# First attention of a two-layer language model: three small transfers per head group issued by SyncE instead of GpSimd

## The chip, the cores and the metric

The kernel runs on one core of one Trainium2 chip. The metric is the device time of one execution in microseconds (us), lower is better. The engines are named as the profile names them: PE (TensorE), DVE (VectorE), ACT (ScalarE), POOL (GpSimd) and SP (SyncE). SP and POOL start transfers; SPq and POOLq are their queues as the profile sees them.

## The reference, cut to what matters

Four sequences of 1024 tokens pass through an embedding, a causal attention, a mixture of 8 experts, a second attention with a time bias, and a mixture of 32 experts. The change lies in the first attention:

```
def _L0_attn_ref(x, Wq, Wk, Wv, Wo):          # x (4, 1024, 256), 16 heads of 16
    q, k, v = (proj(Wq), proj(Wk), proj(Wv))
    q = _apply_rope(q, cos, sin)
    k = _apply_rope(k, cos, sin)
    scores = einsum('bhqd,bhkd->bhqk', q, k) * scale
    scores = where(causal, scores, -inf)
    attn = softmax(scores, axis=-1)
    out = einsum('bhqk,bhkd->bhqd', attn, v)
    out = out.transpose(0, 2, 1, 3).reshape(Bv, Sv, D_MODEL)
    return einsum('bsd,ed->bse', out, Wo)
```

## The kernel before, in words

`attention(nc, t, a, layer)` is built twice; layer 0 is the causal one. Its 64 heads (4 sequences by 16) are taken in `NG` = 16 groups of four. A group `g` goes through 12 steps `(r, kt)`: r is the half of the 1024 queries, kt a block of 128 keys, 4 steps for r = 0 and 8 for r = 1. In a step, for each of the four heads:

- PE computes scores by blocks, keys on partitions (`scores`, L1008), ACT takes the exponential into `attn_prob` (L1094), POOL zeroes the part above the diagonal where the block crosses it (`clear_above`, L1147: the four steps kt = 0 to 3 of r = 0 and kt = 4 to 7 of r = 1), and PE multiplies with V (`times_v`, L1036). V has a column of ones, so row 16 of each head's 32 rows in the accumulator holds the sum of the exponentials.
- ACT moves the accumulator to `oT` after each half (`move`, L1084). It does so one step into the next half, so the second half of group g - 1 is moved in the first step of group g.

The row maxima come from separate work that fills the time between: PE computes scores of the next group, queries on partitions (`pe_max`, L769, into the two banks `attn_ps_aux`), DVE adds the mask and takes the maximum (L788), and when a group is complete, PE turns the maxima (L776), DVE copies them out (L800), and SP stores them with two small transfers as extra rows of the next group's Q (`store_max`, L750). The order of this work between the scores is a list, `order`, made ahead by costs; DVE and PE both follow it, and so it fixes which operations stand ahead of each other on an engine.

The softmax is divided at the end of a group. For group g - 1, during group g:

1. fold (`fold_sums`, L804): a transfer takes the four rows of sums out of `oT` and lays them over 128 partitions, 32 values each (16 KB);
2. DVE inverts them (L1109), at step 4 of group g in its order;
3. store (`store_inverse`, L807): the inverses go to a row buffer in DRAM (16 KB);
4. spread (`spread_inverse`, L812): four transfers bring each head's row back over 16 partitions (64 KB each);
5. DVE multiplies `oT` by them (`dve_norm`, L817), at step 8. After each even group from 2 on, and once after the last group, PE applies the output projection (`pe_out`, L827) and DVE adds it to the residual (L845).

POOL issues the fold after its masks of step 2 (`FOLD_AT`), the store after those of step 5 and the spread after those of step 6; since steps 4 to 7 have no masks, the fold has the masks of kt = 3 behind it and the others have nothing behind them until kt = 4 of r = 1. Each waits for its semaphore in POOL's order: `acc_moved` for the fold, `inverted` for the store, `stored` for the spread.

SP runs through the groups with this loop. The loads of Q and K (twelve transfers of 128 KB, `load_qk`, L738) are for group g + 2, that of V (512 KB, `load_v`, L744) for group g + 1; V's buffer is free when the products of group g - 1 are done.

```
                for g in range(NG):
                    far, near = g + 2, g + 1
                    if far < NG:
                        if g >= 2:
                            sp.wait_ge(scores_full, (g - 1) * NU)
                        load_qk(sp, far, qk_in[far % G])
                    if near < NG:
                        if g >= 1:
                            sp.wait_ge(pv_done, g * NS)
                        load_v(sp, near, v_in[near % G])
```

After that the loop waits for the turn of group g + 1 and issues `store_max`.

Of the kernel before, what the change touches and what calls it, by code (L numbers as in the profile page):

```python
# [22 lines left out]
P = 128  # L23
B, S, D = 4, 1024, 256
TILES = B * S // P
DT = D // P
HEADS, HD = 16, 16
# [647 lines left out]
def attention(nc, t, a, layer):  # L675
# [5 lines left out]
    causal = layer == 0  # L681
    KS = PROD + ROW_MAX + (0 if causal else BIAS_ROWS)
    G = HEADS // GH
    with ExitStack() as own:
# [114 lines left out]
        def dve_turn(dve, g, r, bank, aux_free):  # L799
            dve.tensor_copy(negmT[:, g % 2, r, :], bank[0:2 * NM, 0:P // 2].bitcast(BF16)).then_inc(aux_free, 1)  # L800

        def fold_sums(pool, g, sem):

            pool.dma_start(fold[:], oT[HD:P:32, g % 2, :].rearrange("j (k q) -> j k q", k=32)).then_inc(sem, 16)  # L804

        def store_inverse(pool, sem):
            pool.dma_start(inverse_dram.rearrange("j (k q) -> (j k) q", k=32), fold[:]).then_inc(sem, 16)  # L807

        def spread_inverse(pool, sem):

            for j in range(GH):
                pool.dma_start(rsum[32 * j:32 * j + HD, :], inverse_dram[j:j + 1, :].to_broadcast([HD, S])  # L812
                               ).then_inc(sem, 16)
        SPREAD = 16 * GH

# [129 lines left out]
        with phase(nc, *names, "fixed_in", "masks_ready", "made", "cleared", "aux_full", "aux_free", "negm_ready",  # L945
# [5 lines left out]
             pv_done, acc_moved, folded, inverted, stored, spread, normed, rows_out, stats_ready, chain_sem) = sems[NS_IN:]  # L951
            FIXED_IN = 16 * G * (1 if causal else 2)

            @block.sync
            def _(sp):
                load_qk(sp, 0, qk_in[0])
                load_v(sp, 0, v_in[0])
                load_qk(sp, 1, qk_in[1])

                every = lambda src, rows: src.rearrange("r (o s) -> r o s", o=1).to_broadcast([rows, GH, S])  # L960
                for g in range(G):
                    sp.dma_start(kst[g][PROD:KS, :, :], every(t.key_dram[0:KS - PROD, :], KS - PROD)
                                 ).then_inc(fixed_in, 16)
                    if not causal:
                        sp.dma_start(qst[g][PROD + ROW_MAX:KS, :, :], every(t.far_dram, BIAS_ROWS)
                                     ).then_inc(fixed_in, 16)
                sp.wait_ge(aux_free, aux_no["turn", 0, 0] + 1)
                store_max(sp, 0, 0, m_in[0][0])
# [11 lines that stand above are left out]
                    if not causal and g % 2 == 0 and g:  # L980
                        for i in range(4):
                            sp.wait_ge(aux_free, aux_no["out", g // 2 - 1, i] + 1)
                            store_rows(sp, g // 2 - 1, i, rows_out)
                    if g == 0 and TURNS == 2:
                        sp.wait_ge(aux_free, aux_no["turn", 0, 1] + 1)
                        store_max(sp, 0, 1, m_in[1][0])
                    for r in range(TURNS if near < NG else 0):
                        sp.wait_ge(aux_free, aux_no["turn", near, r] + 1)
                        store_max(sp, near, r, m_in[r][near % G])
                if not causal:  # L990
                    for i in range(4):
                        sp.wait_ge(aux_free, aux_no["out", NG // 2 - 1, i] + 1)
                        store_rows(sp, NG // 2 - 1, i, rows_out)
                    sp.wait_ge(rows_out, 16 * 8 * (NG // 2))
# [138 lines left out]
            def _(pool):  # L1133
# [13 lines left out]
                    pool.affine_select(out=cols, in_=cols, compare_op=ALU.is_ge, fill=0.0, base=0, pattern=[[1, P]],  # L1147
                                       channel_multiplier=-1).then_inc(masked, 1)

                def fold_of(g):  # L1150
                    pool.wait_ge(acc_moved, 2 * (g + 1))
                    if g:
                        pool.wait_ge(spread, SPREAD * g)
                    fold_sums(pool, g, folded)

                def store_of(g):
                    pool.wait_ge(inverted, g + 1)
                    store_inverse(pool, stored)

                def spread_of(g):  # L1160
                    pool.wait_ge(stored, 16 * (g + 1))
                    if g:
                        pool.wait_ge(normed, g)
                    spread_inverse(pool, spread)

                for s, (g, r, kt) in enumerate(places):
                    if crossed(r, kt):
                        for u in range(UNITS):
                            clear_above(s * UNITS + u, kt)
                    if g and s % NS == FOLD_AT[layer]:  # L1170
                        fold_of(g - 1)
                    if g and s % NS == STORE_AT[layer]:
                        store_of(g - 1)
                    if g and s % NS == SPREAD_AT[layer]:
                        spread_of(g - 1)
                fold_of(NG - 1)
                store_of(NG - 1)
                spread_of(NG - 1)
                pool.wait_ge(spread, SPREAD * NG)


def expert_buffers(nc, held, layer, m):
# [750 lines left out]
```

## Time and profile before

| what | value |
|---|---|
| median of 3 runs | 2882.76 us (2880.83 to 2883.08) |
| profiled execution, its own time | 2889.28 us |
| its span, first to last instruction | 2887.5 us |
| first attention | about 299 to 900 us of the span |
| busy in the whole span | PE 79%, DVE 56%, ACT 44%, POOL 22% |
| transfers of the fold | 32 of 16 KB, in both attentions |
| transfers of the store | 32 of 16 KB |
| transfers of the spread | 128 of 64 KB |
| granted clock of TensorE, mean | 0.876 |

A row of time has the start in us, the time taken, the engine, the line, the operation, what it writes and reads, how often it ran back to back, and in brackets the idle time of the engine before it with what ended it. An entry of waits has the engine and line that waited, what it waited for, the total in us, the number of times and the longest. The time from an issue to the landing is given per line of the program: smallest, median, largest.

### The profile page before, as it was taken

What the parts mean: (1) busy time and instruction counts of PE and PEld (TensorE: products, weight loads), DVE (VectorE), ACT (ScalarE), POOL (GpSimd) and SP (SyncE); (2) the same over time, 40 slices, a digit from 0 to 9 for tenths busy, and PEclk for the clock granted to TensorE, in tenths of its full rate; (3) what the DMA queues carried; (4) which work ended last, traced back from release to release, by engine and by line L of the source; (5) the groups of instructions that cost most, each with busy time, mean ns of one, the idle gap of its engine ahead of it and who ended that gap; (6) DMA issues with size and microseconds to landing.
All of it is one profiled execution on the core that took longest, in us unless ns stands there. A gap on an engine that the chain in (4) does not pass through costs nothing. (4 is left out here: it accounts for less than half of the span.)

```text
span 2887.5 us, 75227 instructions
## 1 busy us (share of the span) xinstructions
PE 2288.2 (79%) x29867; PEld 1516.4 (53%) x29867; DVE 1612.8 (56%) x3766; ACT 1272.9 (44%) x2743; POOL 645.0 (22%) x1060
## 2 busy tenths in 40 slices
PE   4673888888885269999995667999999999983384
PEld 3341344434434269999994332566566665643353
DVE  4595777777753401111113657888777878824743
ACT  0242555555562023333331343666666766760032
POOL 7552233333331711111110000000000000001543
PEclk6786899999996579999997787999999999995587
DMA  4247444444401332342223375242332422205455
GB/s 122 73 146 154 65 69 69 69 69 67 67 21 23 115 108 96 96 154 94 96 93 118 98 219 88 36 73 44 54 59 45 68 47 44 48 15 131 111 165 190
DMA packets 217189, 254.02 MB, mean 88 GB/s; under 512 B 39037, under 2 KB 167373, under 8 KB 216710
## 3 DMA queue, kind: packets, MB, share of 16 engines
q1 hardware_dynamic: 173190, 168.80, 28.3%
q0 software_dynamic: 19776, 44.22, 5.1%
q10 hardware_dynamic: 23872, 36.19, 4.0%
q8 instruction: 237, 3.88, 0.6%
q14 instruction: 114, 0.93, 0.1%
HBM read 276.06 MB, written 87.74 MB: 126 GB/s over the span
## 5 line engine op out<-in xcount | busy, mean ns | idle before, releaser
L1094 ACT ACTIVATE attn_prob<-attn_ps_scores_and_out 128x512 f32<-128x512 f32 (+3 forms) x1792 | 873.7, 556 | 586.7 <-PE attn_ps_scores_and_out L1008 337.4
L788 DVE CUSTOM_DVE_ANT_0 attn_junk<-attn_ps_aux,all_bias_strip 128x1024 bf16<-128x1024 f32 x512 | 610.0, 1222 | 133.2 <-PE attn_ps_aux L769 129.6
L769 PE MATMUL attn_ps_aux<-attn_k_rows,attn_q_rows 96*32 96x512 bf16 (+3 forms) x7168 | 546.1, 374 | 119.6 <-DMA attn_k_rows<-qk_parts 73.4
L1008 PE MATMUL attn_ps_scores_and_out<-attn_q_rows,attn_k_rows 122*32 122x512 bf16 (+4 forms) x7168 | 585.9, 363 | 30.9 <-ACT attn_prob L1094 14.4
L788 DVE CUSTOM_DVE_ANT_0 attn_junk<-attn_ps_aux,attn_mask 128x896 bf16<-128x896 f32 (+7 forms) x512 | 361.4, 752 | 92.6 <-PE attn_ps_aux L769 90.3
L769 PEld LDWEIGHTS attn_ps_aux<-attn_k_rows,attn_q_rows 96*32 96x32 bf16 x7168 | 206.7, 99 | 334.6 <-DVE attn_mx L788 135.5
L1008 PEld LDWEIGHTS attn_ps_scores_and_out<-attn_q_rows,attn_k_rows 122*32 122x32 bf16 (+1 forms) x7168 | 221.5, 97 | 224.6 <-ACT attn_prob L1094 82.1
L1629 ACT ACTIVATE experts_hidden<-experts_ps_hidden,kept_b 128x128 f32<-128x128 f32 x568 | 162.7, 368 | 347.1 <-PE experts_ps_hidden L1582 347.1
L1045 PE MATMUL attn_ps_scores_and_out<-attn_prob,attn_v 128*32 128x256 f32 x4096 | 278.6, 382 | 8.7 <-issue 7.9
L1582 PEld LDWEIGHTS experts_ps_hidden<-experts_xT_tile,experts_w 128*128 128x128 f32 x2272 | 267.5, 194 | 8.1 <-DMA experts_w<-L_ffn_W 4.5
L1582 PE MATMUL experts_ps_hidden<-experts_xT_tile,experts_w 128*128 128x128 f32 x2272 | 267.9, 277 | 4.1 <-DMA experts_w<-L_ffn_W 4.1
L1593 PE MATMUL experts_ps_y<-experts_w,experts_hidden 128*128 128x256 f32 x1136 | 256.9, 379 | 0.0
L1147 POOL TENSOR_SCALAR_AFFINE_SELECT attn_prob<-attn_prob 128x128 f32<-128x128 f32 x512 | 157.7, 321 | 332.3 <-ACT attn_prob L1094 325.1
L1593 PEld LDWEIGHTS experts_ps_y<-experts_w,experts_hidden 128*128 128x128 f32 x1136 | 210.3, 190 | 25.7
L1015 PE MATMUL attn_ps_scores_and_out<-all_bias_near,all_eye_by_part 96*32 96x256 bf16 (+2 forms) x2560 | 186.6, 248 | 4.1 <-issue 4.1
L1638 DVE COPY experts_xT_tile<-experts_ps_x 128x256 f32<-128x256 f32 x71 | 30.1, 425 | 282.5 <-PE experts_ps_x L1570 282.5
L1045 PEld LDWEIGHTS attn_ps_scores_and_out<-attn_prob,attn_v 128*32 128x32 f32 x4096 | 140.0, 110 | 81.8 <-issue 18.8
L804 POOL DMA_DIRECT2D attn_sums_folded<-attn_oT x32 | 23.1, 723 | 707.3 <-ACT attn_oT L1084 703.9
L1036 PE MATMUL attn_ps_scores_and_out<-attn_prob,attn_v 128*32 128x512 f32 (+3 forms) x1536 | 168.4, 509 | 11.2 <-POOL attn_prob L1147 3.9
L1665 POOL DMA_INDIRECT y_rows<-experts_y_tile,experts_target_row x71 | 69.0, 972 | 457.8 <-DVE experts_y_tile L1655 451.2
L1655 DVE TENSOR_TENSOR experts_y_tile<-experts_ps_y,kept_b 128x256 f32<-128x256 f32 x71 | 30.1, 425 | 222.1 <-PE experts_ps_y L1593 222.1
L1482 POOL DMA_INDIRECT x_rows<-route_rows,route_pos_i x96 | 98.9, 1030 | 127.6 <-DVE route_pos_i L1408 99.5
(236 smaller groups left out, 2403.9 us busy)
## 6 DMA issues: line engine op xcount, KB each, us to landing
experts_w<-L_ffn_W ACTq DMA_DIRECT2D x142, 1024.0 KB
qk_parts<-proj_part SPq DMA_DIRECT2D x192, 128.0 KB, 2.4
attn_q_rows<-qk_parts SPq DMA_DIRECT2D x192, 128.0 KB, 4.4
attn_k_rows<-qk_parts SPq DMA_DIRECT2D x192, 128.0 KB, 7.2
v_rows<-proj_v_stage SPq DMA_DIRECT2D x16, 1024.0 KB, 5.2
attn_v<-v_rows SPq DMA_DIRECT2D x32, 512.0 KB, 9.4
combine_y_rows<-y_rows SPq DMA_DIRECT2D x24, 512.0 KB, 8.6
experts_x_tile<-x_rows SPq DMA_DIRECT2D x71, 128.5 KB, 2.1
```

The source lines that it names most:

```text
L769: mm = pe.matmul(cols[c:c + CG, h, k0:k1], qst[g % G][0:PROD, j + h, q:q + CG], kst[g % G][0:PROD, j + h, k0:k1], start=True, stop=True)
L788: ins = dve.tensor_tensor_reduce(junk[:, n % 4, h * w:(h + 1) * w], cols[:, h, 0:w], added, 1.0, NEG, ALU.add, ALU.max, mx[:, g % 2, c + h ...
L1008: mm = pe.matmul(bank[c:c + CG], kst[g % G][0:KS, j, kt * P + c:kt * P + c + CG], qst[g % G][0:KS, j, q0:q1], start=True, stop=True)
L1015: mm = pe.matmul(bank[c:c + CG, c0 - q0:c1 - q0], t.eyes[:], t.near[:, c // CG, c0 - o:c1 - o], start=False, stop=True, skip_group_check=True)
L1036: mm = pe.matmul(acc[32 * j:32 * j + 32, at:512], v[:, g % 2, kt, 32 * j:32 * j + 32], prob[:, (n + j) % PROB_SLOTS, at:512], start=first, ...
L1045: mm = pe.matmul(acc[32 * w:32 * w + 32, k * 256:(k + 1) * 256], v[:, g % 2, kt, 32 * j:32 * j + 32], by_w[:, w], start=(first and k == 0) ...
L1094: act.activation(prob[:, n % PROB_SLOTS, at:512], psS[:, n % S_SLOTS, at:512], ACT.Exp).then_inc(probs_ready, 1)
L1147: pool.affine_select(out=cols, in_=cols, compare_op=ALU.is_ge, fill=0.0, base=0, pattern=[[1, P]], channel_multiplier=-1).then_inc(masked, 1)
L1482: pool.indirect_dma_start(t.x_rows[layer], off, xk[k][:, part, j, :], None).then_inc(scattered, 16)
L1582: mm = pe.matmul(psH[:, i % 2, ft * P:ft * P + P], w1[:, i % NW, dt, ft * P:ft * P + P], xT[:, i % 2, dt, :], start=(dt == 0), stop=(dt == ...
L1593: mm = pe.matmul(psY[:, i % 2, 0:D], hT[:, i % 2, ft, :], w2[:, i % NW, ft, :], start=(ft == 0), stop=(ft == FT - 1))
L1629: act.activation(hT[:, i % 2, ft, :], psH[:, i % 2, ft * P:(ft + 1) * P], ACT.Gelu_apprx_tanh, bias=x.b1[:, bass.ds(e * FT + ft, 1)]).then ...
```

## The change

In the first attention (`causal`) the fold, the store and the spread are issued by SP. They stand in its loop in group g for group g - 1, behind Q, K and V and ahead of `store_max`; those of the last group follow the loop. POOL keeps its masks only. The second attention stays as it was.

```
+            def fold_of(eng, g):
+                eng.wait_ge(acc_moved, 2 * (g + 1))
+                if g:
+                    eng.wait_ge(spread, SPREAD * g)
+                fold_sums(eng, g, folded)
+
+            def store_of(eng, g):
+                eng.wait_ge(inverted, g + 1)
+                store_inverse(eng, stored)
+
+            def spread_of(eng, g):
+                eng.wait_ge(stored, 16 * (g + 1))
+                if g:
+                    eng.wait_ge(normed, g)
+                spread_inverse(eng, spread)
...
+                    if causal and g:
+                        fold_of(sp, g - 1)
+                        store_of(sp, g - 1)
+                        spread_of(sp, g - 1)
                     for r in range(TURNS if near < NG else 0):
                         sp.wait_ge(aux_free, aux_no["turn", near, r] + 1)
                         store_max(sp, near, r, m_in[r][near % G])
-                if not causal:
+                if causal:
+                    fold_of(sp, NG - 1)
+                    store_of(sp, NG - 1)
+                    spread_of(sp, NG - 1)
+                    sp.wait_ge(spread, SPREAD * NG)
+                else:
...
-                    if g and s % NS == FOLD_AT[layer]:
-                        fold_of(g - 1)
-                    if g and s % NS == STORE_AT[layer]:
-                        store_of(g - 1)
-                    if g and s % NS == SPREAD_AT[layer]:
-                        spread_of(g - 1)
-                fold_of(NG - 1)
-                store_of(NG - 1)
-                spread_of(NG - 1)
-                pool.wait_ge(spread, SPREAD * NG)
+                    if not causal and g and s % NS == FOLD_AT[layer]:
+                        fold_of(pool, g - 1)
+                    if not causal and g and s % NS == STORE_AT[layer]:
+                        store_of(pool, g - 1)
+                    if not causal and g and s % NS == SPREAD_AT[layer]:
+                        spread_of(pool, g - 1)
+                if not causal:
+                    fold_of(pool, NG - 1)
+                    store_of(pool, NG - 1)
+                    spread_of(pool, NG - 1)
+                    pool.wait_ge(spread, SPREAD * NG)
```

SP's order in the first attention before, from the row maxima of group 2 to those of group 3. The names are the line, the transfer's target and source, and its shape; `attn_negmT` holds the turned row maxima.

```order
L750 DMA attn_q_rows<-attn_negmT 1x32x128 x2
L738 DMA attn_q_rows<-qk_parts 16x4x1024 x6
L738 DMA attn_k_rows<-qk_parts 16x4x1024 x6
L744 DMA attn_v<-v_rows 128x8x128
L750 DMA attn_q_rows<-attn_negmT 1x32x128 x2
```

The same place now:

```order
L750 DMA attn_q_rows<-attn_negmT 1x32x128 x2
L738 DMA attn_q_rows<-qk_parts 16x4x1024 x6
L738 DMA attn_k_rows<-qk_parts 16x4x1024 x6
L744 DMA attn_v<-v_rows 128x8x128
L804 DMA attn_sums_folded<-attn_oT 128x1x32
L807 DMA attn_one_over_sums_rows<-attn_sums_folded 128x32
L812 DMA attn_one_over_sums<-attn_one_over_sums_rows 16x1024 x4
L750 DMA attn_q_rows<-attn_negmT 1x32x128 x2
```

Six transfers stand between V and the next row maxima; nothing else on SP moved.

POOL's order at the beginning of the first attention before; `attn_prob` holds the exponentials that the masks work on:

```order
L1147 AFFINE_SELECT attn_prob<-attn_prob 128x128 x44
L804 DMA attn_sums_folded<-attn_oT 128x1x32
L1147 AFFINE_SELECT attn_prob<-attn_prob 128x128 x4
L807 DMA attn_one_over_sums_rows<-attn_sums_folded 128x32
L812 DMA attn_one_over_sums<-attn_one_over_sums_rows 16x1024 x4
L1147 AFFINE_SELECT attn_prob<-attn_prob 128x128 x28
```

POOL's whole order in the first attention now:

```order
L1157 UNCONDITIONAL_BRANCH
L1161 MEMSET attn_mask 128x1024
L1163 AFFINE_SELECT attn_mask<-attn_mask 128x128
L1172 AFFINE_SELECT attn_prob<-attn_prob 128x128 x512
L66 UNCONDITIONAL_BRANCH
```

The masks follow each other with no wait but for ACT's blocks. The orders of PE, DVE and ACT are the same as before.

## Rows read from the trace of the kernel before

**Rows 1.** Stretch table, first attention: stretch, length, busy time (instructions) per engine, clock, transfers.

```profile
299.00:899.75 600.75, 500.36 (x8502) 234.85 (x8494) 403.15 (x1115) 340.57 (x800) 209.43 (x608) 0.95 0.38 60
```

**Rows 2.** Waits, 300 to 900 us: who, for what, total us, times, longest.

```profile
PEld attn_ps_aux L769 <- DVE attn_mx L788: 78.3, 120, 3.9
DVE attn_sums_folded L1109 <- DMA attn_sums_folded<-attn_oT: 58.8, 16, 11.6
PE attn_ps_aux L769 <- DVE attn_mx L788: 31.3, 39, 3.0
```

**Rows 3.** Waits, 857 to 890 us (the last two groups).

```profile
DVE attn_sums_folded L1109 <- DMA attn_sums_folded<-attn_oT: 22.3, 2, 11.6
```

**Rows 4.** Order of time on SP, from the loads in group 2 to the next row maxima.

```profile
366.70 2.77 SPq L738 DMA_DIRECT2D attn_k_rows<-qk_parts  x6
369.52 0.43 SPq L744 DMA_DIRECT2D attn_v<-v_rows  x1
400.47 1.14 SPq L750 DMA_DIRECT2D attn_q_rows<-attn_negmT  x2
```

**Rows 5.** Line L744, 369 to 370 us: V's landing in group 2.

```profile
DMA to landing us min/median/max: 9.5/9.5/9.5
```

**Rows 6.** Order of time in group 2: ACT's move, fold, inversion, spread.

```profile
368.45 0.62 ACT L1084 ACTIVATE attn_oT<-attn_ps_scores_and_out 128x512 f32<-128x512 f32 x1
...
373.94 0.73 POOL L804 DMA_DIRECT2D attn_sums_folded<-attn_oT  x1 [0.25 <-issue]
...
379.30 0.35 DVE L1109 RECIPROCAL attn_sums_folded<-attn_sums_folded 128x32 f32<-128x32 f32 x1 [3.58 <-DMA attn_sums_folded<-attn_oT]
...
381.95 1.94 POOL L812 DMA_DIRECT2D attn_one_over_sums<-attn_one_over_sums_rows  x4 [1.43 <-DMA attn_one_over_sums_rows<-attn_sums_folded]
```

**Rows 7.** The same for groups 4 and 11: V's issue and landing, inversion.

```profile
440.31 0.43 SPq L744 DMA_DIRECT2D attn_v<-v_rows  x1
...
DMA to landing us min/median/max: 10.5/10.5/10.5
...
452.12 0.35 DVE L1109 RECIPROCAL attn_sums_folded<-attn_sums_folded 128x32 f32<-128x32 f32 x1 [4.82 <-DMA attn_sums_folded<-attn_oT]
...
706.14 0.43 SPq L744 DMA_DIRECT2D attn_v<-v_rows  x1
...
DMA to landing us min/median/max: 7.7/7.7/7.7
...
715.51 0.35 DVE L1109 RECIPROCAL attn_sums_folded<-attn_sums_folded 128x32 f32<-128x32 f32 x1 [1.29 <-DMA attn_sums_folded<-attn_oT]
```

**Rows 8.** Order of time in the chain behind the last group.

```profile
876.43 0.60 ACT L1084 ACTIVATE attn_oT<-attn_ps_scores_and_out 128x512 f32<-128x512 f32 x1 [0.91 <-PE attn_ps_scores_and_out L1036]
...
877.32 0.72 POOL L804 DMA_DIRECT2D attn_sums_folded<-attn_oT  x1 [1.44 <-ACT attn_oT L1084]
...
879.75 0.35 DVE L1109 RECIPROCAL attn_sums_folded<-attn_sums_folded 128x32 f32<-128x32 f32 x1 [10.73 <-DMA attn_sums_folded<-attn_oT]
...
882.37 1.96 POOL L812 DMA_DIRECT2D attn_one_over_sums<-attn_one_over_sums_rows  x4 [1.42 <-DMA attn_one_over_sums_rows<-attn_sums_folded]
...
886.30 1.23 DVE L817 TENSOR_TENSOR attn_on<-attn_oT,attn_one_over_sums 128x1024 f32<-128x1024 f32 x1 [6.20 <-DMA attn_one_over_sums<-attn_one_over_sums_rows]
```

**Rows 9.** PE in group 15: products behind the masks of kt = 3 and kt = 7.

```profile
859.70 0.43 PE L1036 MATMUL attn_ps_scores_and_out<-attn_prob,attn_v 128*32 128x128 f32 x8 [0.50 <-POOL attn_prob L1147]
...
875.93 0.43 PE L1036 MATMUL attn_ps_scores_and_out<-attn_prob,attn_v 128*32 128x128 f32 x8 [0.76 <-POOL attn_prob L1147]
```

**Rows 10.** Issue to landing: row stores (L861), first Q loads (L738, 257 us), V alone (812 us).

```profile
DMA to landing us min/median/max: 1.9/2.1/3.4
...
DMA to landing us min/median/max: 2.9/3.5/4.1
...
DMA to landing us min/median/max: 3.8/3.8/3.8
```

**Rows 11.** Waits of PE for DVE, 375 to 382 us and 713.5 to 718 us.

```profile
PE attn_ps_aux L769 <- DVE attn_mx L788: 1.9, 2, 1.6
...
PEld attn_ps_aux L769 <- DVE attn_mx L788: 0.2, 1, 0.2
```

More of the change, by code:

```diff
@@ L800, in dve_turn, with fold_sums, store_inverse, spread_inverse @@
             dve.tensor_copy(negmT[:, g % 2, r, :], bank[0:2 * NM, 0:P // 2].bitcast(BF16)).then_inc(aux_free, 1)
[L802 to L809, printed above, removed]
+        def fold_sums(eng, g, sem):
+            eng.dma_start(fold[:], oT[HD:P:32, g % 2, :].rearrange("j (k q) -> j k q", k=32)).then_inc(sem, 16)
+        def store_inverse(eng, sem):
+            eng.dma_start(inverse_dram.rearrange("j (k q) -> (j k) q", k=32), fold[:]).then_inc(sem, 16)
+        def spread_inverse(eng, sem):
             for j in range(GH):
-                pool.dma_start(rsum[32 * j:32 * j + HD, :], inverse_dram[j:j + 1, :].to_broadcast([HD, S])
+                eng.dma_start(rsum[32 * j:32 * j + HD, :], inverse_dram[j:j + 1, :].to_broadcast([HD, S])
                                ).then_inc(sem, 16)
@@ L1148, in clear_above @@
                                        channel_multiplier=-1).then_inc(masked, 1)
[L1150 to L1164, printed above, removed]
                 for s, (g, r, kt) in enumerate(places):
```

## The prediction

> **What bounds the kernel now.** I read the page for the size of the first attention, the stretch table for its balance, the waits for who stands still, and then the order of time around one group. The first attention takes some 600 of 2887.5 us and no engine is full in it: PE is busy 500.4 us, DVE 403.2, ACT 340.6, POOL 209.4 [rows 1]. PE and DVE hand banks of `aux` to each other, so either can hold up the other. The waits show where they slip: DVE waits 58.8 us in 16 waits for the fold to land, PE 31.3 us and its weight loads 78.3 us for DVE's maxima [rows 2].
>
> Of the 16 fold waits, two with 22.3 us belong to the last two groups, where DVE has no maxima left to do [rows 3]. The other 14 share 58.8 - 22.3 = 36.5 us. In group 2, SyncE issues twelve Q/K loads, the last six from 366.70, and V at 369.52 [rows 4]. V lands 9.5 us after its issue, at 379.0 [rows 5]. The sums are ready at 368.45 + 0.62 = 369.07, POOL reaches the fold only at 373.94, and DVE, idle for 3.58 us, inverts at 379.30 [rows 6]: 5.4 us behind the fold's issue, but 0.3 us behind V's landing. The same happens elsewhere: group 4 inverts at 452.12, V landed at 440.31 + 10.5 = 450.8; group 11 inverts at 715.51, V landed at 706.14 + 7.7 = 713.8 [rows 7]. With nothing else under way the same fold is there 2.4 us after its issue (877.32 to 879.75) [rows 8]. So what ends DVE's wait is mostly **not POOL's late issue but the loads that the fold shares the transfer engines with**. A fold on POOL's own queue did not get ahead of SyncE's loads.
>
> **The change, part by part.** Per group one fold, one store and four spread transfers leave POOL's order and enter SyncE's, behind V and ahead of the next row maxima; 96 transfers in all. No byte, operation of DVE, PE or ACT, or count of transfers changes.
>
> *POOL's side.* POOL loses 16 issues of the fold at 0.72, 16 sets of spreads at 1.94, the stores between them, and its waits [rows 6, 8]. Does anybody wait for that? The masks of kt = 3 stand behind the fold, and PE waits 0.50 us for them; but for the masks of kt = 7, with no transfer ahead of them, it waits 0.76 us [rows 9]. That wait is the mask's own time, so I cost this at 0. What covers it is ACT, which hands over the blocks no faster. Bounds: 15 × 0.5 = 7.5 us gained if the row misleads, nothing lost.
>
> *SyncE's side.* Six more issues a group. Behind them stand the next row maxima, which PE's scores need. POOL's spread is issued by 383.89 in group 2 [rows 6], SyncE's next row maxima go at 400.47 [rows 4]: 16.6 us of slack, cost 0; if a shorter group had 10 us less, still 0. V is ahead of the fold in the order and its issue does not move: 0.
>
> *The fold's landing in the 14 groups.* It is now issued at about 370.0 in group 2 instead of 373.94, directly behind V. I call d its landing after V's. The trace has no small transfer right behind V on this queue. Lower end: it overtakes, 2.4 us after issue [rows 8]. Upper end: it starts only when V has landed, d = 2.4. Nearest rows: now, on another queue, the inversion comes 0.3, 1.3 and 1.7 us after V [rows 5 to 7]. The data is 16 KB behind V's 512 KB, which alone takes 3.8 us with its latency [rows 10]; I take the smallest gap seen, **d = 0.3**, as the fold will have been waiting in the ring, not on its way.
> - Seven groups are of the long kind (1, 2, 4, 6, 8, 10, 12), where DVE waits 3 to 5 us (3.58 and 4.82 in groups 2 and 4 [rows 6, 7]) and PE stands still with it: 1.6 us at its longest in group 2 [rows 11]. Groups 2 and 4 would invert at 379.3 and 451.1: 0 and 1.0 us earlier, mean 0.5. PE is waiting, so I pass it on whole: 7 × 0.5 = 3.5 us.
> - Seven are of the short kind (3, 5, 7, 9, 11, 13, 14). Group 11 would invert when DVE comes, at 714.22, 1.29 us earlier [rows 7]. PE waits for DVE there 0.2 us only, in its weight loads [rows 11], so I pass on a quarter: 7 × 1.29 × 0.25 = 2.3 us; bounds none and all of it, 9.0.
>
> A rule of the Trainium skill speaks against the change here (DMA: Bandwidth & Descriptors, Queues, rings and completion order): each transfer engine takes turns between the queues that have work. By it the fold would have turns of its own on POOL's queue and would lose them behind V, and the sum would be a loss, as in rival 3. In groups 2, 4 and 11 the trace does not agree: the fold landed after V every time.
>
> *The exposed chain at the end.* From the last move of ACT, 876.43 + 0.60, to the normalization at 886.30 are 9.3 us in which the path waits for these three hops [rows 8]. On SyncE, small transfers out of SBUF land after 1.9 to 2.1 us, and one that reads DRAM after 2.9 at best [rows 10]. Fold: 2.1 against 2.7 from ACT's end to the inversion, saves 0.6. Store: 2.1 against 2.3 from the end of the inversion (880.10) to the first spread (882.37), saves 0.2. Spread: four issues of 0.43 (as V has [rows 4]) put the last 1.3 us behind the first; with 2.9 that is 4.2 against 3.9, costs 0.3, and with 2.1 it is 3.4, saves 0.5. I take 0.8 us saved; ends: 1.5 saved, 1 lost. Group 15's chain is earlier too, but PE's output needs the last group with it: 0.
>
> **Sum:** 3.5 + 2.3 + 0.8 = 6.6 us. The profiled execution takes 2889.28 us (span 2887.5), which becomes 2882.7; the median of the runs shown, 2882.76, lies 6.5 us below it, and becomes **2876.2 us**. What DVE waits for next is then V's landing, that is the twelve loads ahead of it.
>
> **Rivals.**
> 1. *The gain stays off the path* (chance 0.22). DVE inverts earlier and PE, busy 83% of the stretch, is no sooner done; only the chain's 0.8 and up to 3 us of the long groups are left: 2879 to 2883, call it 2880. For it: PE's balance [rows 1]. Against it: PE's stalls in groups 2 and 4.
> 2. *The fold overtakes* (0.13). Issued at 370.0 it would land at 372.4, before DVE comes at 375.72 (379.30 less 3.58): all 36.5 us of waits go. PE was idle 1.6 of DVE's 3.6 us in group 2 [rows 11]; at that share 16 us, with the chain 17: 2866. Against it: on POOL's queue it could not overtake.
> 3. *Slower* (0.20): **the fold crawls behind V.** Its source is four partitions, cut into 128 pieces of 128 bytes, and all stand behind V's in SyncE's ring. At d = 1.5 the long groups invert 0.7 us later than now on average, 7 × 0.7 = 4.9 us, the short ones about as now, and the chain gains nothing: +5, **2888**. At d = 2.4 it is 7 × 1.6 + 7 × 0.9 × 0.5 = 14: 2897. The balance tips near d = 1.0. For it: the gap is already 1.3 and 1.7 us in two of the three groups read. Against it: 0.3 in group 2.
>    The Trainium skill (same page, Why a DMA increments its semaphore by 16 and not by 1) states that a transfer runs on as many engines as divide the outermost lengths of both sides; here that would be four of sixteen, which feeds this rival.
> 4. *The change does nothing it says* is out: the issue order shows the move. That SyncE's waits make its row maxima late has the 16.6 us of slack against it and is left in rival 3's chance.
>
> **How the numbers follow.** Forecast 0.45, rivals 0.22, 0.13 and 0.20. 0.2% of this kernel is 5.8 us, about what a measurement can tell from no change. The forecast passes it if its sum holds, not if half the passing-on fails: 0.32 over, 0.13 under. Faster: 0.32 + 0.13 = 0.45. Same: 0.13 + 0.22 = 0.35. Slower: 0.20. The range reaches from below rival 2 to just above rival 3 at d = 1.5: 2862 to 2890; its far end at 2897 and a gain of all 36.5 us stay outside.
>
> **What would show it.** Right: folds issued some 4 us earlier on SPq; the inversion 0.2 to 0.5 us behind V's landing; the 14 waits fall from 36.5 to some 24 to 28 us; the wait of PE for POOL's masks stays; the end chain 8 to 9 us. Wrong: inversions a microsecond or more behind V (rival 3), or folds that land before V (rival 2); PE's waits for DVE unchanged with shorter fold waits (rival 1); later row maxima.

## The result, and the profile after

| | before | after |
|---|---|---|
| median of four executions | 2882.92 us (2880.83 to 2886.3) | 2856.7 us (2850.1 to 2862.26) |
| ratio, 95% interval | | 0.9907 (0.9883 to 0.9931) |
| profiled execution, its span | 2889.28, 2887.5 us | 2862.26, 2860.5 us |
| granted TensorE clock, whole span | 0.876 | 0.882 |

The change saves 26.2 us, four times the 6.6 us forecast, and its median lies below the range of 2862 to 2890 us. The same kernel measured a second time gave 0.9951 (change_again, below), some 14 us, which is twice the forecast and would lie inside the range. So the size of the gain is less sure than the first interval alone says.

The stretch table of the changed kernel, in the columns of [rows 1]:

```profile
299.00:900.00 601.00, 504.90 (x8576) 249.15 (x8577) 410.72 (x1143) 347.28 (x808) 158.45 (x522) 0.95 0.38 62
```

POOL gave up 51 us of its 209 us, the others fitted a little more work into the same time. Take the first attention from DVE's first memset of `one_over_sums` (257.39 us before, 258.02 after) to the start of its last normalization (886.30 [rows 8], 863.22): 628.9 us before, 605.2 after. **23.7 us are gained there**; the profiled executions differ by 27.0 us in all. The rest of the kernel, which no kernel of this study edits, took 2250 to 2273 us in the 14 profiled executions, so one execution's total is a coarse measure, and I compare attentions. These vary too: the changed kernel's took 605.2 us in one profiled execution and 610.5 us in another.

The waits of the changed kernel from 300 to 890 us, to hold against [rows 2]:

```profile
PEld attn_ps_aux L769 <- DVE attn_mx L788: 69.3, 124, 1.6
DVE attn_sums_folded L1134 <- DMA attn_sums_folded<-attn_oT: 40.1, 10, 16.3
...
PE attn_ps_aux L769 <- DVE attn_mx L788: 22.0, 37, 1.2
PEld attn_ps_scores_and_out L1061 <- POOL attn_prob L1172: 22.8, 84, 1.1
PE attn_ps_scores_and_out L1061 <- POOL attn_prob L1172: 2.8, 12, 0.8
```

The waits for the fold are 10 instead of 16. Two of these, 6.21 and 16.34 us, belong to the last two groups; the 14 groups that the prediction spoke of share 40.1 - 22.5 = 17.6 us where there were 36.5. PE's longest wait for DVE fell from 3.0 to 1.2 us, its weight loads' from 3.9 to 1.6. PE's waits for POOL's masks stayed small (before, 28.5 and 3.9 us in the same window).

Groups 2 and 4 in order of time (rows of SPq and DVE), for [rows 4 to 7]:

```profile
367.70 0.43 SPq L744 DMA_DIRECT2D attn_v<-v_rows  x1
368.25 0.62 SPq L804 DMA_DIRECT2D attn_sums_folded<-attn_oT  x1
...
378.54 1.71 SPq L812 DMA_DIRECT2D attn_one_over_sums<-attn_one_over_sums_rows  x4
396.53 1.17 SPq L750 DMA_DIRECT2D attn_q_rows<-attn_negmT  x2
...
436.37 1.75 SPq L744 DMA_DIRECT2D attn_v<-v_rows  x1
438.22 0.60 SPq L804 DMA_DIRECT2D attn_sums_folded<-attn_oT  x1
445.81 0.35 DVE L1134 RECIPROCAL attn_sums_folded<-attn_sums_folded 128x32 f32<-128x32 f32 x1 [2.45 <-DMA attn_sums_folded<-attn_oT]
446.18 0.34 SPq L807 DMA_DIRECT2D attn_one_over_sums_rows<-attn_sums_folded  x1
```

V's issue and landing, line L744, in those two groups:

```profile
DMA to landing us min/median/max: 8.4/8.4/8.4
...
DMA to landing us min/median/max: 9.6/9.6/9.6
```

In group 4 V lands at 436.37 + 9.6 = 445.97 and DVE inverts at 445.81, after a wait for the fold. The fold, issued behind V on V's own queue, was there 0.16 us **before** V. In group 2 DVE inverts at 375.68, V lands at 376.10: 0.42 us. In the eight of the 14 groups in which DVE still waited, the inversion came 0.1 to 1.1 us ahead of V's landing; in the same eight groups before, 0.2 to 1.4 us behind it. The next row maxima are issued 16 us after the spread's last issue (380.25 to 396.53), so nothing is late on SyncE.

The chain behind the last group, for [rows 8]:

```profile
855.12 0.60 ACT L1109 ACTIVATE attn_oT<-attn_ps_scores_and_out 128x512 f32<-128x512 f32 x1 [0.90 <-PE attn_ps_scores_and_out L1061]
855.74 0.59 SPq L804 DMA_DIRECT2D attn_sums_folded<-attn_oT  x1
857.74 0.35 DVE L1134 RECIPROCAL attn_sums_folded<-attn_sums_folded 128x32 f32<-128x32 f32 x1 [16.34 <-DMA attn_sums_folded<-attn_oT]
858.12 0.34 SPq L807 DMA_DIRECT2D attn_one_over_sums_rows<-attn_sums_folded  x1
859.55 1.69 SPq L812 DMA_DIRECT2D attn_one_over_sums<-attn_one_over_sums_rows  x4
863.22 1.23 DVE L817 TENSOR_TENSOR attn_on<-attn_oT,attn_one_over_sums 128x1024 f32<-128x1024 f32 x1 [5.12 <-DMA attn_one_over_sums<-attn_one_over_sums_rows]
```

From ACT's end (855.72) to the normalization it is 7.5 us instead of 9.3, so 1.8 us are saved. The fold takes 2.0 (2.7), the inversion with the store 1.8 (2.6), the spread 3.7 (3.9).

**Where the time went in the groups.** Between a group's wait for the fold and its normalization DVE does the same row of work in every group of one kind. So I add, per group, DVE's wait and the time from the inversion's start to the normalization's start. Sums over seven groups each, in us:

| | long: wait | long: inversion to norm. | short: wait | short: inversion to norm. |
|---|---|---|---|---|
| before | 26.65 | 80.09 | 9.85 | 70.0 |
| after | 16.78 | 70.19 | 0.8 | 77.8 |

The long groups give 9.9 us of wait and, quite apart from that, another 9.9 us of work that goes faster. The short groups lose nearly all their waits and give 1.25 us: 79.85 becomes 78.6. With the chain's 1.8 that is 22.8 of the 23.7 us.

The second 9.9 us go with TensorE's clock. The stretch table over the inversion to the normalization of group 8, before:

```profile
599.99:612.60 12.61, 10.50 (x116) 3.66 (x116) 9.86 (x20) 5.28 (x10) 2.51 (x5) 0.73 0.09 23
```

and after:

```profile
588.87:598.60 9.73, 8.52 (x124) 2.89 (x124) 9.54 (x18) 6.76 (x14) 0.00 (x0) 1.00 0.11 30
```

Before, the granted clock was at 1.2 GHz for a part of the stretch (0.73 in the mean: 0.27 x 2 x 12.61 = 6.8 us), after at 2.4 GHz all along, and the same work took 2.9 us less. At full clock DVE sets the pace there: it is busy 9.54 of 9.73 us. Just before the clock fell, at 601.9 us, PE had stood still for DVE from 599.6 to 601.2 us, as the waits of the kernel before from 596 to 602 us show:

```profile
PEld attn_ps_aux L769 <- DVE attn_mx L788: 2.5, 1, 2.5
PE attn_ps_aux L769 <- DVE attn_mx L788: 1.6, 1, 1.6
```

From 310 us to 20 us before the attention's end the record of the granted clock has 44.4 us at 1.2 GHz before and 20.5 after; the attention's first 48 us, at 1.2 GHz in both kernels, are left out. Of these, 27.3 and 3.4 us lie between the inversion and the normalization of a long group, so the whole difference lies there. At 2.9 us for 6.8 it is worth some 10 us, an estimate that agrees with the 9.9 measured.

Not every standstill of PE here is a wait for DVE. In group 1 PE also stands still with no engine or transfer named (`issue`: the profile shows nothing that it waited for). These are PE's rows there in the kernel before and in the second profile of the changed kernel (change_again):

```profile
344.46 0.40 PE L1008 MATMUL attn_ps_scores_and_out<-attn_q_rows,attn_k_rows 98*32 98x512 bf16 x4 [3.07 <-issue]
...
346.87 0.62 PE L1033 MATMUL attn_ps_scores_and_out<-attn_q_rows,attn_k_rows 98*32 98x512 bf16 x4 [4.26 <-issue]
```

In the changed kernel's first profile it was 1.5 us. In group 6 the changed kernel has such a standstill too, of 2.1 and 3.4 us in its two profiles. What it is stays open, and it varies between executions of one kernel. The other five long groups (2, 4, 8, 10, 12) are steadier: they wait 19.7 us before and 11.2 and 12.7 after, and from inversion to normalization they take 57.5 us before and 48.6 in both profiles after, 9.73 us each. So 8.8 of the second 9.9 us repeat.

### The profile page after: what moved, and what is told of

It is laid out like the page before. It is cut to its first block and busy times, and to the rows that moved or that the text cites. A ratio compares the mean times of both kernels' runs of the same rounds, so it can differ in the third digit from the quotient of the medians.

```text
span 2860.5 us, 75227 instructions
## 1 busy us (share of the span) xinstructions
PE 2271.1 (79%) x29867; PEld 1513.2 (53%) x29867; DVE 1612.1 (56%) x3766; ACT 1271.5 (44%) x2743; POOL 592.4 (21%) x964
## 5 line engine op out<-in xcount | busy, mean ns | idle before, releaser
L769 PE MATMUL attn_ps_aux<-attn_k_rows,attn_q_rows 96*32 96x512 bf16 (+3 forms) x7168 | 541.1, 370 | 111.4 <-DMA attn_k_rows<-qk_parts 73.3
L804 POOL DMA_DIRECT2D attn_sums_folded<-attn_oT x16 | 11.5, 721 | 703.0 <-ACT attn_oT L1109 703.0
```

The source lines that it names most:

```text
L769: mm = pe.matmul(cols[c:c + CG, h, k0:k1], qst[g % G][0:PROD, j + h, q:q + CG], kst[g % G][0:PROD, j + h, k0:k1], start=True, stop=True)
```

## The experiments

Three theories stood when the first kernels were written. **A**: the time at which the fold is issued counts, through DVE's waits. **B**: SyncE's queue as such is faster, or the store and spread, or POOL's relief, bring the gain. **C**: a good part comes through TensorE's clock, which falls after PE's stalls. The table has what was measured, with ratios to the kernel before as run beside each set (2883.78 us median for the first four, 2876.72 for the next four, 2887.01 for the last four). The attention and the columns right of it are from one profiled execution each; the last is the time at 1.2 GHz, from 310 us to 20 us before the attention's end.

| kernel | median | ratio (95%) | attention | long: wait, then to norm. | short: wait, then to norm. | 1.2 GHz |
|---|---|---|---|---|---|---|
| fold_on_sp | 2864.88 | 0.9927 (0.9895, 0.996) | 604.5 | 16.0, 71.9 | 2.2, 77.0 | 13.7 |
| rest_on_sp | 2877.88 | 0.9991 (0.9972, 1.001) | 615.3 | 24.2, 74.7 | 8.1, 70.6 | 27.3 |
| pool_fold_early | 2863.4 | 0.9935 (0.9907, 0.9963) | 612.6 | 18.7, 75.1 | 6.3, 73.3 | 23.9 |
| stall_after | 2886.05 | 1.0011 (0.9986, 1.0035) | 621.4 | 15.8, 84.1 | 2.2, 78.5 | 34.1 |
| pe_fill_before | 2872.27 | 0.9991 (0.9966, 1.0016) | 622.7 | 24.6, 71.2 | 11.8, 70.5 | 34.1 |
| invert_later_before | 2861.05 | 0.9957 (0.9931, 0.9983) | 608.3 | 9.9, - | 0.0, - | 17.1 |
| invert_later_after | 2858.36 | 0.993 (0.9902, 0.9958) | 602.5 | 5.6, - | 0.0, - | 17.1 |
| fold_ahead_of_v | 2854.29 | 0.9923 (0.9891, 0.9954) | 599.2 | 6.9, 74.7 | 0.0, 79.0 | 13.7 |
| change_again | 2874.39 | 0.9951 (0.9931, 0.9972) | 610.5 | 18.9, 75.5 | 2.6, 77.3 | 17.1 |
| ahead_again | 2867.36 | 0.9924 (0.9897, 0.9952) | 600.3 | 9.2, 75.8 | 0.0, 79.7 | 10.2 |
| fold_on_act | 2868.99 | 0.9939 (0.9918, 0.996) | 610.8 | 9.6, 79.1 | 2.3, 77.8 | 20.5 |
| pe_fill_8_before | 2883.7 | 0.9982 (0.9961, 1.0003) | 619.0 | 26.7, 72.8 | 9.6, 71.1 | 13.7 |

### Which of the moved transfers

**fold_on_sp**: the kernel before with the fold alone on SyncE.

```diff
+                    if causal and g:
+                        fold_of(sp, g - 1)
                     for r in range(TURNS if near < NG else 0):
...
-                    if g and s % NS == FOLD_AT[layer]:
-                        fold_of(g - 1)
+                    if not causal and g and s % NS == FOLD_AT[layer]:
+                        fold_of(pool, g - 1)
```

> Only the fold is issued by SyncE; store and spread go back to POOL. Theory A (the gain is the fold's: behind V on SyncE's ring it lands with V or just before it, and the shorter stalls keep PE's clock up): 2855 to 2862 us, 14 fold waits near 18 us, half-clock stretches in the attention near 20 us instead of 44. Theory B (the gain comes from store and spread, or from POOL no longer waiting between masks): 2875 to 2883 us, the waits near 36 us.

**rest_on_sp**: store and spread alone on SyncE, the fold left on POOL.

```diff
+                    if causal and g:
+                        store_of(sp, g - 1)
+                        spread_of(sp, g - 1)
                     for r in range(TURNS if near < NG else 0):
...
-                    if g and s % NS == STORE_AT[layer]:
-                        store_of(g - 1)
-                    if g and s % NS == SPREAD_AT[layer]:
-                        spread_of(g - 1)
+                    if not causal and g and s % NS == STORE_AT[layer]:
+                        store_of(pool, g - 1)
+                    if not causal and g and s % NS == SPREAD_AT[layer]:
+                        spread_of(pool, g - 1)
```

> The other half: store and spread by SyncE, the fold by POOL at its old place. Theory A: no gain, 2880 to 2884 us, 14 fold waits 33 to 37 us. Theory B: 2857 to 2865 us.

The fold alone brings the change's gain (0.9927 beside 0.9907). The other five transfers of a group, and the relief of POOL's order that goes with them, bring none that can be measured (0.9991, its interval holds 1). Its one profiled attention was shorter than before, 615.3 us, at 27.3 us at 1.2 GHz; that is one execution, and its median doesn't bear it out. It also shows how far single profiles of a kernel with the late fold lie apart: its five steadier long groups wait 16.1 us and take 54.0 to the normalization, where the kernel before has 19.7 and 57.5.

### Queue or time of the issue

**pool_fold_early**: the kernel before, the fold still on POOL's queue, but placed two steps earlier in POOL's order.

```diff
-FOLD_AT, INVERT_AT, STORE_AT, SPREAD_AT = (2, 2), (4, 5), (5, 6), (6, 7)
+FOLD_AT, INVERT_AT, STORE_AT, SPREAD_AT = (0, 2), (4, 5), (5, 6), (6, 7)
```

> The kernel before with the fold issued by POOL after the masks of step 0 instead of step 2, some 4 us earlier, still on POOL's queue. Theory A1 (it is the queue: on POOL's own queue the fold lands only when the loads have drained): the seven long waits stay at 3 to 5 us, the short ones go; 2876 to 2882 us. Theory A2 (it is the time of the issue, whatever the queue): 14 waits below 18 us and 2850 to 2862 us.

Group 4 of it in order of time, rows of SPq, POOL and DVE:

```profile
441.43 2.04 SPq L744 DMA_DIRECT2D attn_v<-v_rows  x1
442.06 0.72 POOL L804 DMA_DIRECT2D attn_sums_folded<-attn_oT  x1 [0.42 <-ACT attn_oT L1084]
450.49 0.35 DVE L1109 RECIPROCAL attn_sums_folded<-attn_sums_folded 128x32 f32<-128x32 f32 x1 [2.07 <-DMA attn_sums_folded<-attn_oT]
```

and the landings of V and of the fold there:

```profile
DMA to landing us min/median/max: 10.6/10.6/10.6
...
DMA to landing us min/median/max: 8.4/8.4/8.4
```

The fold lands at 450.46 on POOL's queue, V at 452.03. Here the fold is issued 0.6 us ahead of V (in groups 2, 8 and 12 it goes first) to 1.9 us behind it. In groups 4, 8 and 12 it lands 1.4 to 1.6 us ahead of V, in 1, 2, 6 and 10 up to 0.4 ahead, in 3, 5, 9, 13 and 14 0.2 to 0.6 behind, in 7 and 11 still 1.1 and 1.5 behind; with the late issue it was behind V in every group. The gain, 0.9935, is that of fold_on_sp. So the time of the issue does most of it, not the queue. The waits are 25.0 us where fold_on_sp has 18.2, so some part of them may be the queue's. The fold still takes 8.4 us where it takes 2.4 alone [rows 8]. The Trainium skill's rule that transfer engines take turns between queues (DMA: Bandwidth & Descriptors, Queues, rings and completion order), which the prediction set aside, fits group 4 in part: the fold is issued 0.6 us behind V and lands 1.6 us ahead of it.

**fold_on_act**: the change with the fold on ScalarE's queue, directly behind ACT's move; store and spread on SyncE.

```diff
                     if causal and g:
-                        fold_of(sp, g - 1)
                         store_of(sp, g - 1)
...
                         move(*places[s - 1][0:2])
+                        if causal and r == 0:
+                            fold_of(act, g - 1)
```

> The changed kernel with the fold issued by ACT, right behind its move, on ACT's own queue; store and spread stay on SyncE. If only the time of the issue counts, not the queue: the 14 waits 7 to 20 us and the time within 3 us of the change, plus what 16 x 0.6 us of issuing cost ACT. If the place behind V on SyncE's queue costs something: waits below 7 us and 3 to 8 us less than the change.

Group 4 there, rows of the two queues and DVE:

```profile
442.26 1.71 SPq L744 DMA_DIRECT2D attn_v<-v_rows  x1
442.66 0.53 ACTq L804 DMA_DIRECT2D attn_sums_folded<-attn_oT  x1
...
449.93 0.35 DVE L1136 RECIPROCAL attn_sums_folded<-attn_sums_folded 128x32 f32<-128x32 f32 x1 [0.47 <-DMA attn_sums_folded<-attn_oT]
...
460.62 1.22 DVE L817 TENSOR_TENSOR attn_on<-attn_oT,attn_one_over_sums 128x1024 f32<-128x1024 f32 x1
```

A third queue gives the same time as the changed kernel run beside it (change_again below: 0.9939 beside 0.9951, attention 610.8 beside 610.5 us). DVE waits 9.3 us less in the long groups, and the way to the normalization is 3.6 us longer, so the shorter waits were passed on in part at most. Group 4 shows why: 0.47 us of wait and 10.69 to the normalization are 11.16 us. The short group 3 of the kernel before has 0.72 + 10.45 = 11.17:

```profile
417.67 0.35 DVE L1109 RECIPROCAL attn_sums_folded<-attn_sums_folded 128x32 f32<-128x32 f32 x1 [0.72 <-DMA attn_sums_folded<-attn_oT]
...
428.12 1.22 DVE L817 TENSOR_TENSOR attn_on<-attn_oT,attn_one_over_sums 128x1024 f32<-128x1024 f32 x1
```

In no profile where the inversion keeps its place do wait and work together fall below 11 us, in either kind of group, nor does the work of a long group alone below 9.73. So some 1.4 us of wait are free in a long group too, and only what lies above costs time.

**fold_ahead_of_v**, and the same kernel again as **ahead_again**: the change with the fold one place earlier in SyncE's order.

```diff
                         load_qk(sp, far, qk_in[far % G])
+                    if causal and g:
+                        fold_of(sp, g - 1)
                     if near < NG:
...
                     if causal and g:
-                        fold_of(sp, g - 1)
                         store_of(sp, g - 1)
```

> The changed kernel with SyncE issuing the fold ahead of V instead of behind it; V then waits for the fold's condition, 1 us or so. If the place in the ring decides when the fold lands: it lands behind the Q and K loads but ahead of V's 512 KB, 3 us or more earlier, the 14 waits go to about 3 us, 2838 to 2850 us. If the fold is bound by something else: 2852 to 2860 us. If V comes too late for its group: PE waits at L1061 and over 2860 us.

> The fold ahead of V once more. If DVE's last waits (6.9 us instead of 17.6) are worth anything: 3 to 8 us below the change, 0.985 to 0.990 of the kernel before. If not: within 3 us of the change.

Group 8 of fold_ahead_of_v, rows of SPq and DVE:

```profile
577.82 2.77 SPq L738 DMA_DIRECT2D attn_k_rows<-qk_parts  x6
580.70 0.60 SPq L804 DMA_DIRECT2D attn_sums_folded<-attn_oT  x1
581.34 0.47 SPq L744 DMA_DIRECT2D attn_v<-v_rows  x1
587.19 0.35 DVE L1135 RECIPROCAL attn_sums_folded<-attn_sums_folded 128x32 f32<-128x32 f32 x1 [0.86 <-DMA attn_sums_folded<-attn_oT]
...
597.51 1.22 DVE L817 TENSOR_TENSOR attn_on<-attn_oT,attn_one_over_sums 128x1024 f32<-128x1024 f32 x1
```

Ahead of V it still needs 6.5 us, with twelve Q/K loads before it, and the waits fall by another 10 us. Group 8 is at the same floor: 0.86 + 10.32 = 11.18 us. The long groups' sum is 81.6 and 85.0 us instead of 87.0 and 94.4. The two profiled attentions, 599.2 and 600.3 us, are the shortest of the study, the ratios 0.9923 and 0.9924 repeat well, but their intervals overlap with those of the change's 0.9907 and 0.9951 (run side by side, 0.9924 beside 0.9951). It is likely the better place; the medians don't settle it.

### Who passes a wait on

**stall_after**: the change with two memsets of a scratch tile, which nothing reads, behind each of the first 14 inversions on DVE.

```diff
                         dve.reciprocal(fold[:], fold[:]).then_inc(inverted, 1)
+                        if causal and g < NG - 2:
+                            for _ in range(2):
+                                chain(dve.memset(idle[:], 0.0))
```

> The changed kernel with two idle fills of DVE (128x512 each, some 0.5 us) behind each of the first 14 inversions: about 14 x 1.1 = 15 us of DVE time more, no transfer changed. The result of these fills is used nowhere. If a stall of DVE costs only itself: at most 15 us more, 2857 to 2872 us. If it also takes TensorE's clock down (theory C): 18 to 27 us more, 2875 to 2884 us, with half-clock stretches back near 40 us.

A long group of it over the same stretch, group 4, in the columns of [rows 1]:

```profile
450.32:461.44 11.12, 8.73 (x128) 2.88 (x124) 10.65 (x22) 7.08 (x15) 0.00 (x0) 1.00 0.13 27
```

At full clock the stretch is 11.12 us, as in groups 2, 10 and 12; in the change it is 9.73. So 1.4 us on DVE cost 1.4 us. In a short group, 9, in order of time on DVE:

```profile
640.75 0.35 DVE L1135 RECIPROCAL attn_sums_folded<-attn_sums_folded 128x32 f32<-128x32 f32 x1
641.16 0.48 DVE L1138 MEMSET attn_idle<- 128x512 f32 x1
641.82 0.48 DVE L1138 MEMSET attn_idle<- 128x512 f32 x1 [0.17 <-DVE attn_idle L1138]
...
652.01 1.22 DVE L818 TENSOR_TENSOR attn_on<-attn_oT,attn_one_over_sums 128x1024 f32<-128x1024 f32 x1
```

The normalization starts 11.26 us after the inversion, and in the change's group 9 it is 11.25 without the memsets. A short group has that slack: PE sets its pace. The attention grew by 16.2 us. In the long groups the way to the normalization is 13.9 us longer, 7 x 1.4 = 9.7 by the memsets and the rest with the clock (34.1 us at 1.2 GHz instead of 20.5), less 1.0 of wait; the short groups grew by 2.1. Of that rest of 4.2 us, 2.0 lie in group 1, where PE stood still for 3.7 us with nothing named. The medians say at least as much: 1.0011 against 0.9951 and 0.9907 are 17 and 30 us.

The same shows in the order of time on DVE for the short group 11, before:

```profile
715.51 0.35 DVE L1109 RECIPROCAL attn_sums_folded<-attn_sums_folded 128x32 f32<-128x32 f32 x1 [1.29 <-DMA attn_sums_folded<-attn_oT]
725.63 1.22 DVE L817 TENSOR_TENSOR attn_on<-attn_oT,attn_one_over_sums 128x1024 f32<-128x1024 f32 x1
```

and after:

```profile
696.85 0.35 DVE L1134 RECIPROCAL attn_sums_folded<-attn_sums_folded 128x32 f32<-128x32 f32 x1
708.10 1.22 DVE L817 TENSOR_TENSOR attn_on<-attn_oT,attn_one_over_sums 128x1024 f32<-128x1024 f32 x1
```

1.29 + 10.12 = 11.41 us before, 11.25 after. In all kernels where the inversion keeps its place the short groups' sum lies between 78.6 and 82.3 us, whatever the wait in it, 0 to 11.8.

**invert_later_before** and **invert_later_after**: DVE's inversion one step later in its order, in either kernel.

```diff
-FOLD_AT, INVERT_AT, STORE_AT, SPREAD_AT = (2, 2), (4, 5), (5, 6), (6, 7)
+FOLD_AT, INVERT_AT, STORE_AT, SPREAD_AT = (2, 2), (5, 5), (5, 6), (6, 7)
```

> The kernel before with DVE's inversion ordered one step later (5 instead of 4), some 2 to 3 us of maxima ahead of it; all transfers on POOL as before. Theory A' (what counts is only whether DVE stands still at the inversion, on whatever queue the fold travels): the 14 waits fall below 12 us, 2852 to 2865 us, as much as the change gains. If SyncE's queue itself is the gain: 2876 to 2884 us. If the spread comes too late for the multiplication then: new waits at L817 of 1 to 2 us each and 2870 us or more.

> The same one step on the changed kernel. Theory A': the remaining 17.6 us of waits nearly vanish, 2838 to 2850 us. If what is left in the change is bounded by PE alone: 2853 to 2860 us.

Not a transfer is touched in the first, and its ratio is 0.9957, a gain of half the change's or more: the waits fall to 9.9 us because DVE comes later. On top of the change the same edit shows no clear gain (0.993). So both ways seem to remove the same standstill.

### The clock by itself

**pe_fill_before** and **pe_fill_8_before**: the kernel before; in the seven long groups PE computes the next score unit 4 or 8 times more, ahead of the maxima product that waits for DVE. The copies are overwritten by the real scores.

```diff
+                for _ in range(8):
+                    for c in range(0, P, CG):
+                        pe.matmul(bank[c:c + CG], kst[g % G][0:KS, j, kt * P + c:kt * P + c + CG],
+                                  qst[g % G][0:KS, j, q0:q1], start=True, stop=True)
...
+                    if x in filled:
+                        fill(pe, *filled[x][1:])
```

> The kernel before with 16 more score products ahead of the product of maxima at which PE stands still in the seven long groups: a fourfold copy of the next score unit into the same slot, overwritten by the unit itself. It adds 7 x 1.6 us of PE work in time in which PE waits for DVE; DVE's fold waits (36.5 us) stay. Theory C (the stall lets TensorE's clock fall, and that costs time of its own): half-clock stretches fall from 44 to below 30 us and the time by 5 to 12 us, 2872 to 2878 us, though PE does more. If the clock is a bystander: 2883 to 2890 us.

> The kernel before with eight copies of the next score unit ahead of the standing product of maxima in the seven long groups (7 x 2.1 us of PE work more, four copies took 1.04 us). Theory C (TensorE's clock falls because PE stands still there, and that costs time of its own): half-clock stretches 15 to 30 us instead of 44, attention 612 to 622 us instead of 629, in spite of unchanged fold waits. If the clock does not depend on these stalls: stretches 38 to 50 us and 629 to 640 us.

Group 8 of pe_fill_8_before, rows of PE and DVE in order of time:

```profile
599.42 2.44 PE L1064 MATMUL attn_ps_scores_and_out<-attn_q_rows,attn_k_rows 98*32 98x512 bf16 x32
...
601.04 0.35 DVE L1128 RECIPROCAL attn_sums_folded<-attn_sums_folded 128x32 f32<-128x32 f32 x1 [4.49 <-DMA attn_sums_folded<-attn_oT]
```

and its stretch from the inversion to the normalization:

```profile
601.04:610.77 9.73, 8.15 (x124) 2.81 (x121) 9.53 (x18) 5.35 (x11) 2.50 (x5) 1.00 0.11 30
```

Here DVE waits even longer for the fold (4.49 us) than before (3.47), but PE works meanwhile, its clock stays at 2.4 GHz, and the stretch is 9.73 us instead of 12.61. Over the seven long groups the wait is unchanged (26.7 beside 26.65), the way to the normalization 72.8 instead of 80.09, and the attention 9.9 us shorter in this execution, with some 7 x 2.4 = 17 us more work on PE. Four copies left 34.1 us at 1.2 GHz, but only 3.4 of them between a long group's inversion and normalization. Both kernels kept 2.4 GHz there in all of groups 2, 4, 6, 8, 10 and 12; in the kernel before the clock fell there in five of these six, and in rest_on_sp, with the same late fold, in three. In group 1 it fell with the copies too: there PE stood still 3.5 and 3.9 us with nothing named. The medians, though, show no gain: both ratios hold 1 in their intervals (0.9991, 0.9982). So the profiles, one of each kernel, show that the clock falls behind PE's standstill and what that costs in a group; what it is worth in the median, less what the copies cost, is not shown.

### The change once more

**change_again**: the changed kernel, not edited.

> The changed kernel once more, beside the next three on one chip, since executions spread by some 10 us: 0.988 to 0.993 of the kernel before. Its attention, from DVE's first fill to the end's last normalization, 600 to 608 us, half-clock stretches 15 to 25 us.

0.9951 beside 0.9907: the intervals overlap only at 0.9931. The attention was 610.5 us, with 94.4 in the long groups instead of 87.0. Of that, 5.3 us lie between inversion and normalization, all of it in groups 1 and 6, behind PE's unnamed standstills of 4.3 and 3.4 us (1.5 and 2.1 in the first profile). Against the kernel before the long groups give 12.3 us here, the short groups none and the end chain 1.6; the other 4.5 of the 18.4 us lie outside these stretches. So the near-complete account of the first profile (22.8 of 23.7) is in part luck. Both intervals stay below 1; the two ratios are 14 and 26 us.

## Why the prediction was off

*SyncE's side and POOL's side at 0*: held. rest_on_sp gains nothing that can be measured, the waits for masks stay small, the row maxima have 16 us of slack.

*The fold's landing in the 14 groups* **failed**, and with it the sentence that DVE waits "mostly not" for POOL's late issue "but" for the loads. I had read [rows 5 to 7] as if the fold could land only behind V, whenever issued, and set d = 0.3 us. Both are needed for the wait: issued 4 to 6.5 us behind V, the fold came behind everything; issued 0.5 to 1.9 us behind it, it lands at most 1.5 us behind V and often ahead, though it still takes 7 to 10 us beside the loads. On SyncE's queue d was -0.1 to -1.1 us where DVE still waited, and as V itself landed 0.9 to 1.1 us sooner after its issue in groups 2 and 4, the long groups' waits fell by 9.9 us where 3.5 stood in the sum. What refutes my sentence is pool_fold_early: same queue, earlier issue, and 11.5 us of the 36.5 are gone.

*Passing on whole in the long groups* held for what the change took away: stall_after pays 1.4 us for 1.4. It would not hold for the last 1.4 us of a wait, which fold_on_act and fold_ahead_of_v show to be free. *A quarter in the short groups* was rather too much: they gave 1.25 us of the 9.85 that DVE waited, against 2.3 in the sum.

*The end chain* was mis-sized: 1.8 us saved against 0.8. The store's hop gave 0.8, not 0.2, the fold's 0.7, not 0.6, and the spread's 0.3.

*TensorE's clock* **was no term at all**, and it is as large as the waits: 9.9 us in the long groups, of which 8.8 repeat in the second profile. Its sign was in the traces before: the same stretch of DVE's work took 9.73 us in group 2 and 12.61 in group 8 at a granted clock of 0.73. The standstill of [rows 11] alone would not have shown it, as the clock held through the stretch behind that one.

With the terms of the first profile the sum is 9.9 + 9.9 + 1.25 + 1.8 = 22.8 us against 6.6; with those of change_again it is 12.3 + 0 + 1.6 = 13.9. Of the rivals, the second (the fold overtakes, 2866) comes nearest, but in its mechanism only by a part: the fold did not land after 2.4 us, half the waits stayed, and it owes its size to the clock. Rival 1 is true of the short groups alone. Rival 3 had the wrong sign for d.

**Open:** how the gain splits between waits and clock in the median, as they move together in every kernel but the two with copies; what PE stands still for in groups 1 and 6 where the profile names nothing; whether the fold ahead of V beats the change; and by what order the pieces of V and fold were served, which no row shows.

## What to carry to other kernels

When a small transfer lands together with large ones, ask what it would do if issued earlier before calling the large ones the cause; an early issue on the same queue is a one-number experiment. Price a wait by who sets the pace: add the wait and the work behind it per group, and where that sum is constant the wait is free. Where PE stands still in a wait, look at the granted clock of the stretch behind it, for the stall can be paid a second time there. And profile the same kernel twice before an account by terms is trusted.

## What was not expected of the hardware

A 16 KB transfer that takes 2.4 us alone took 8.4 us on a queue of its own beside the Q/K loads and V (and 10.5 at most), yet in group 4 of pool_fold_early it landed 1.6 us before V, which had been issued 0.6 us ahead of it. On V's own queue and behind V it was there (group 4 after) 0.16 us before V had landed whole, so on one queue too a later small transfer can be complete first. And a stretch of equal work took 9.73 us at a granted clock of 1.00, 11.34 at 0.85 and 12.61 at 0.73, where PE had stood still for DVE just before, in group 8 for 1.6 us. The same 1.6 us in group 2 were followed by no fall within the stretch. The rows of groups 2, 4 and 8 in the kernel before:

```profile
379.30:389.03 9.73, 7.45 (x116) 2.67 (x116) 9.53 (x18) 5.36 (x11) 2.51 (x5) 1.00 0.11 30
452.12:463.46 11.34, 9.06 (x116) 3.25 (x116) 9.62 (x18) 5.47 (x11) 2.51 (x5) 0.85 0.10 27
599.99:612.60 12.61, 10.50 (x116) 3.66 (x116) 9.86 (x20) 5.28 (x10) 2.51 (x5) 0.73 0.09 23
```
